# Cross-attention and top-2 mixture of experts: routing by lists of token numbers, results added to the output by accumulating DMAs

### What does this kernel compute?

```python
x = x + xattn(layernorm(x), ctx_768)     # x: 8 x 224 x 512, ctx_768: 8 x 750 x 384, float32
x = x + ffn(layernorm(x))

def ffn(x):                               # 1792 tokens, 8 experts, 2 for each token
    xf = x.reshape(N, d)
    scores = softmax(xf @ w_gate)
    weights, idx = top_k(scores, 2)
    ...                                   # a token's place in its expert: count of earlier ones
    exp_x = zeros((8, 2048, d)).at[flat_e, pos_c].add(xf[tok] * vmask)
    h = einsum('ecd,edf->ecf', exp_x, c_fc)          # 512 -> 1536
    a, g = split(h, 2)
    exp_out = einsum('ecf,efd->ecd', silu(a) * g, c_proj)   # 768 -> 512
    gathered = exp_out[flat_e, pos_c]
    return (gathered * weights).sum over the 2 experts of a token
```

### What does the change do?

`project` no longer scatters rows. It stores each normed tile once, in token order (`xn`), and the residual straight into the output. Beside them it writes lists: for each slot an entry of 8 bytes, token number and gate weight, by two indirect scatters per tile from GpSimd. The list is first filled with entries (token 0 or a running number, weight 0), and 24 further scatters from the first three tiles put tokens that an expert doesn't take, at weight 0, behind its list. The gate weights are computed in `project` now, with exponentials on ScalarE. `experts` loads for each step a list of 128 entries, GpSimd gathers the rows by it with an indirect DMA, ScalarE scales the result by the listed weight as it leaves PSUM, and GpSimd adds it to the output with an indirect DMA that accumulates. ScalarE and VectorE now split the next expert's weights, half in each of an expert's first two steps, and ScalarE starts their loads; expert 1's load moves from the end of `project` to the start of `experts`. `combine` and the zero filling of `slots` are gone. The least number of steps per expert is 3 where it was 2.

```diff
-MINSTEPS = 2
+MINSTEPS = 3
...
# project
-                sp.dma_start(dram["x2"][b], xr[b % XRS]).then_inc(x2_stored[b % XRS], 16)
+                sp.dma_start(dram["out_pq"][b], xr[b % XRS]).then_inc(x2_stored[b % XRS], 16)
+                for q in range(QT):
+                    T = b * QT + q
+                    sp.wait_ge(xn_done, T + 1)
+                    sp.dma_start(dram["xn"][T], xn[T % XNS]).then_inc(xn_stored[T % XNS], 16)
...
-            for dst, src in expert_weights(dram, stage, 1):
-                sp.dma_start(dst, src).then_inc(w1_loaded, 16)
...
-                        nc.gpsimd.indirect_dma_start(out=dram["slots"], out_offset=bass.IndirectOffsetOnAxis(ap=pos[:, j, T:T + 1], axis=0),
-                                                     in_=xn[T % XNS], in_offset=None).then_inc(scattered[T % XNS], 16)
+            def write_list(no, entry):
+                return nc.gpsimd.indirect_dma_start(out=dram["tokens"], out_offset=bass.IndirectOffsetOnAxis(ap=no, axis=0),
+                                                    in_=entry, in_offset=None)
...
+                        for e in range(E):
+                            write_list(spare_no[:, T, e:e + 1], spare_token[:, T]).then_inc(spared, 16)
...
+                        write_list(place_no[:, T, j:j + 1], token[:, T, j]).then_inc(listed, 16)
...
+            def exponentials(g):
+                act.wait_ge(top_ready, g + 1)
+                for T in groups[g]:
+                    last = nc.scalar.activation(expo[:, T % XNS], top[:, T], ACT.Exp, bias=down0[:, T:T + 1], accum_out=sums[:, T % XNS:T % XNS + 1])
+                last.then_inc(expo_done, 1)
...
# attend
-                    if s == 3:
-                        clear_slots(b)
...
# experts, SyncE
+            def body(buf, before, g, e, k):
+                sp.wait_ge(x_loaded, g * 16 + 32)
+                list_x(g + 2)
                 if before is not None:
-                    sp.wait_ge(y_done, g + 1)
-                    store(g - 1)
+                    sp.wait_ge(y_added, g * 16)
+                list_y(g)
...
# experts, GpSimd
+            def gather(g):
+                pool.wait_ge(x_listed, g * 16 + 16)
                 pool.sem_inc(passed, 1)
...
+                nc.gpsimd.indirect_dma_start(out=xg[:], out_offset=None, in_=dram["xn"].rearrange("t p d -> (t p) d"),
+                                             in_offset=bass.IndirectOffsetOnAxis(ap=x_token[:, 0:1].bitcast(U32), axis=0)).then_inc(x_loaded, 16)
+
+            def add(g):
+
+                pool.wait_ge(y_done, g + 2)
+                pool.sem_inc(passed, 1)
+                nc.gpsimd.indirect_dma_start(out=dram["out_rows"], out_offset=bass.IndirectOffsetOnAxis(ap=y_token[:, 0:1].bitcast(U32), axis=0),
+                                             in_=y[:], in_offset=None, compute_op=ALU.add).then_inc(y_added, 16)
+
+            def body(g):
+                pool.wait_ge(x_turned, g + 2)
+                pool.sem_inc(passed, 1)
+                gather(g + 2)
+                add(g - 1)
...
# experts, ScalarE
-                act.wait_ge(y_stored, g * 16 + 16)
-                nc.scalar.copy(y[:], ps_y[:]).then_inc(y_done, 1)
+                act.wait_ge(y_listed, g * 16 + 16)
+                nc.scalar.activation(y[:], ps_y[:], ACT.Copy, scale=y_token[:, 1:2]).then_inc(y_done, 1)
...
+                if k is not None and not is_last(e):
+                    half = PIECES // 2
+                    weights_high(e + 1, 1 - buf, range(k * half, (k + 1) * half))
+                    act.wait_ge(w_ready, e * PIECES + (k + 1) * half)
+                    if e + 2 < E:
+                        for dst, src in expert_half(dram, stage, e + 2, k):
+                            act.dma_start(dst, src).then_inc(w_loaded[k], 16)
...
# experts, VectorE
+                if k is not None and not is_last(e):
+                    weights_low(e + 1, 1 - buf, range(k * PIECES // 2, (k + 1) * PIECES // 2))
...
# block_kernel
-        combine(nc, dram, const)
```

More of the change, by code:

```diff
@@ L65 @@
 BLOCKS = MAXSTEPS + 3
-ROOM = E * KMAX + 3
+SLOTS = E * KMAX * STEP
+SPARE = 3
+assert SPARE * TQ >= 2 * STEP - 1
+assert TOKENS == KMAX * STEP
 OC = ID // P
@@ L414, in expert_weights, with expert_half @@
             (stage[:, FC_PIECES:PIECES, :].rearrange("p h (c d) -> p (h c) d", d=D), proj))
+def expert_half(dram, stage, e, i):
+    fc, proj = expert_weights(dram, stage, e)
+    half = PIECES // 2
+    if i == 0:
+        return ((fc[0][:, 0:half], fc[1][:, 0:half]),)
+    return ((fc[0][:, half:], fc[1][:, half:]), proj)
 def weight_piece(w1, w2, part, c):
@@ L425, in project @@
 def project(nc, dram, const):
-    ident, logits, top, stage, pos, table, w1, w2 = (const[k] for k in ("ident", "logits", "top", "stage", "pos", "table", "w1_0", "w2_0"))
-    o_loaded, o_high, o_low, out_stored, w1_loaded = (const[k] for k in ("o_loaded", "o_high", "o_low", "out_stored", "w1_loaded"))
+    ident, stage, table, w1, w2 = (const[k] for k in ("ident", "stage", "table", "w1_0", "w2_0"))
+    o_loaded, o_high, o_low, out_stored = (const[k] for k in ("o_loaded", "o_high", "o_low", "out_stored"))
     view = late_views(const)
@@ L453, in project @@
         iota = sb("iota_e", [TQ, E])
+        logits = sb("logits", [TQ, NT, E])
+        top = sb("top", [TQ, NT, 8])
+        ids = sb("ids", [TQ, NT], I32)
+        token = sb("token", [TQ, NT, 2, 2])
+        place_no = sb("place_no", [TQ, NT, 2], U32)
+        blank = sb("blank_list", [E * KMAX, STEP, 2])
+        spare_token = sb("spare_token", [TQ, SPARE, 2])
+        spare_no = sb("spare_no", [TQ, SPARE, E], U32)
+        order = sb("token_order", [TQ, SPARE])
+        beyond_no = sb("beyond_no", [TQ, SPARE, E], I32)
+        beyond = sb("beyond_list", [TQ, SPARE, E])
+        back = sb("back", [TQ, SPARE])
+        to_spare = sb("to_spare", [TQ, SPARE, E])
+        least = sb("least_slot", [TQ, SPARE, E])
+        spare = sb("spare", [TQ, QT, E])
+        spare_at = sb("spare_at", [TQ, QT, E])
+        down0 = sb("minus_top", [TQ, NT])
+        expo = sb("expo", [TQ, XNS, 8])
+        sums = sb("exp_sums", [TQ, XNS])
+        picked = sb("picked", [TQ, 2, QT, E])
+        posf = sb("posf", [TQ, 2, QT])
         thr = sb("thresholds", [1, KMAX])
@@ L500, in project @@
         ranks_read = sem("ranks_read")
-        pos_ready = sem("pos_ready")
-        scattered = [sem(f"scattered{i}") for i in range(XNS)]
+        token_ready = sem("token_ready")
+        top_ready = sem("top_ready")
+        expo_done = sem("expo_done")
+        xn_stored = [sem(f"xn_stored{i}") for i in range(XNS)]
+        blank_ready = sem("blank_ready")
+        blanked = sem("blanked")
+        spare_ready = sem("spare_ready")
+        spared = sem("spared")
+        listed = sem("listed")
         x2_stored = [sem(f"x2_stored{i}") for i in range(XRS)]
@@ L624, in _ @@
             turned_copy(B)
+            for g in range(B - 2, B + 1):
+                exponentials(g)
         @block.vector
@@ L702, in place, with unrouted @@
                 for j in range(2):
-                    last = nc.vector.tensor_tensor(picked[:, j, 0:n], hot[:, g % 3, j, 0:n], slot[:, 0:n], ALU.mult)
-                step(last)
+                    nc.vector.tensor_tensor(picked[:, j, 0:n], hot[:, g % 3, j, 0:n], slot[:, 0:n], ALU.mult)
+                step(nc.vector.tensor_tensor(token[:, t0:t1, 1, 1], token[:, t0:t1, 0, 1], expo[:, at, 1], ALU.mult))
                 step(nc.vector.tensor_reduce(posf[:, :, 0:n], picked[:, :, 0:n], AX.X, ALU.add))
-                nc.vector.tensor_copy(pos[:, :, t0:t1], posf[:, :, 0:n]).then_inc(pos_ready, 1)
+                nc.vector.tensor_copy(place_no[:, t0:t1].rearrange("p n j -> p j n"), posf[:, :, 0:n]).then_inc(token_ready, 1)
+                if t0 < SPARE:
+                    unrouted(g, t0, min(n, SPARE - t0))
+            def unrouted(g, t0, n):
+                of = slice(t0, t0 + n)
+                nc.vector.tensor_tensor(spare_at[:, 0:n], slot[:, 0:n], to_spare[:, of], ALU.add)
+                step(nc.vector.tensor_tensor(spare[:, 0:n], slot[:, 0:n], least[:, of], ALU.is_ge))
+                step(nc.vector.scalar_tensor_tensor(out=spare[:, 0:n], in0=both[:, g % 2, 0:n], scalar=1.0, in1=spare[:, 0:n],
+                                                    op0=ALU.is_lt, op1=ALU.mult))
+                step(nc.vector.tensor_tensor(spare[:, 0:n], spare[:, 0:n], spare_at[:, 0:n], ALU.mult))
+                nc.vector.tensor_tensor(spare_no[:, of], spare[:, 0:n], beyond[:, of], ALU.add).then_inc(spare_ready, 1)
             def weights_low(c):
@@ L738, in step_table @@
                 step(nc.vector.tensor_reduce(blocks[:], passed_e[:], AX.X, ALU.add))
-                step(nc.vector.tensor_tensor(table[:, 2 * E + 1:2 * E + 1 + BLOCKS], blocks[:], steps[:], ALU.add))
+                step(nc.vector.tensor_tensor(blocks[:], blocks[:], steps[:], ALU.add))
```

(132 more changed lines are left out.)

131 lines of the change are left out of this document (49 added, 82 removed).

### What does the profiler show before the change?

How to read it: one execution, slowest core, us unless ns; L and a number is a source line. 1 busy time by engine, 2 the same in 40 slices (tenths; PEclk the granted TensorE clock), 3 DMA queues, 4 the chain that set the end, 5 groups by cost and what they waited for, 6 DMA issues and landing times. The chain is left out here.

```text
span 1794.1 us, 29873 instructions
## 1 busy us (share of the span) xinstructions
PE 1643.3 (92%) x11237; PEld 1466.9 (82%) x11238; DVE 1024.5 (57%) x2318; ACT 788.9 (44%) x1802; POOL 658.9 (37%) x772
## 2 busy tenths in 40 slices
PE   6899999999999999999999999799598999999970
PEld 3799999998998998998999998677487888888760
DVE  6577777777777777677677677668421112112115
ACT  5455655665565565665656656323111112212110
POOL 4123233223223223233232232336636642745306
PEclk9899999999999999999999999899699999999995
DMA  6022022022031031031040032465543414414029
GB/s 243 1 74 60 9 72 62 9 80 62 7 88 48 7 96 40 7 104 38 6 113 23 7 94 86 152 193 172 189 141 141 146 35 146 144 37 146 33 69 296
DMA packets 121081, 155.96 MB, mean 87 GB/s; under 512 B 8480, under 2 KB 89776, under 8 KB 120928
## 3 DMA queue, kind: packets, MB, share of 16 engines
q1 hardware_dynamic: 109440, 110.89, 20.6%
q0 software_dynamic: 10944, 43.05, 6.8%
q10 hardware_dynamic: 576, 0.40, 0.1%
HBM read 93.50 MB, written 60.82 MB: 86 GB/s over the span
## 5 line engine op out<-in xcount | busy, mean ns | idle before, releaser
L1054 POOL TENSOR_TENSOR prob<-ipa_exp,rsum 112x8 f32<-112x8 f32 x128 | 26.0, 203 | 725.7 <-DVE rsum L1253 725.7
L1651 PE MATMUL ps_h<-w,x_slotsT 128*128 128x512 f32 x1152 | 278.9, 401 | 9.1 <-POOL w L1540 7.5
L1220 DVE TENSOR_TENSOR pT_l<-ps_ring,pT_h 125x448 fp32r<-125x448 f32 x384 | 237.8, 620 | 64.3 <-ACT pT_h L1107 63.6
L1651 PEld LDWEIGHTS ps_h<-w,x_slotsT 128*128 128x128 f32 x1152 | 217.8, 191 | 58.2 <-issue 8.4
L1363 PE MATMUL ps_ring<-ident,prob 112*125 112x112 f32 x1536 | 230.0, 273 | 2.0 <-DVE pT_l L1220 1.0
L1058 POOL TENSOR_SCALAR prob<-prob,rsum 112x746 f32<-112x746 f32 x256 | 228.1, 904 | 0.0
L1139 ACT ACTIVATE prob<-ps_s,nmax 112x746 f32<-112x746 f32 x256 | 226.2, 886 | 0.0
L1363 PEld LDWEIGHTS ps_ring<-ident,prob 112*125 112x125 f32 x1536 | 209.3, 190 | 6.1 <-issue 3.1
L1107 ACT CAST pT_h<-ps_ring 125x448 fp32r<-125x448 f32 x384 | 207.1, 540 | 10.1 <-PE ps_ring L1363 1.7
L1381 PE MATMUL ps_ring<-pT_h,V 125*128 125x224 f32 x768 | 182.3, 283 | 26.9 <-DVE pT_l L1220 25.8
L1341 PE MATMUL ps_ring<-ctxT_h,weights 128*128 128x376 f32 x768 | 205.3, 348 | 1.3 <-DVE ctxT_l L1202 1.3
(11 more groups left out here) (206 smaller groups left out, 3055.6 us busy)
## 6 DMA issues: line engine op xcount, KB each, us to landing
stage<-in_L_ffn_c_fc POOLq DMA_DIRECT2D x6, 3072.0 KB, 11.2
slots_scratch<-zero SPq DMA_DIRECT2D x5, 3584.0 KB, 14.7
slots_scratch<-zero SPq DMA_DIRECT2D x3, 3840.0 KB, 15.9
stage<-in_L_ffn_c_proj POOLq DMA_DIRECT2D x6, 1536.0 KB, 7.4
x_slots<-slots_scratch SPq DMA_DIRECT2D x34, 256.0 KB, 2.7
slots_scratch<-y SPq DMA_DIRECT2D x32, 256.0 KB, 2.1
oT_scratch<-oT SPq DMA_DIRECT2D x64, 112.0 KB, 2.3
weights<-oT_scratch SPq DMA_DIRECT2D x8, 896.0 KB, 5.9
```

The source lines that it names most:

```text
L1220: last = nc.vector.tensor_tensor(pT[1][at], ps[0:KC, 0:4 * TQ].rearrange("p (c n) -> p c n", c=4), pT[0][at].bitcast(F32), ALU.subtract)
L1651: mm = nc.tensor.matmul(ps_h[:, j], xT[:, a, c], W1[buf][:, m, c, j * 512:(j + 1) * 512], start=(n == 0), stop=(n == 3 * XC - 1))
```

### How fast was the old version?

| | us |
|---|---|
| median of 3 runs | 1797.91 |
| lowest, highest | 1795.72, 1797.92 |
| profiled execution, its own time | 1795.76 |
| its span in the trace | 1794.1 |
| TensorE busy in the span | 1643.3 (92%) |
| VectorE busy | 1024.5 (57%) |
| ScalarE busy | 788.9 (44%) |
| GpSimd busy | 658.9 (37%) |

### What did the forecast say?

Before the last 52 us, the prediction took the expert stage as bound by TensorE, then the combine stage as wholly on the path. Gains of 42 + 15 less 6 made 51 us, so 1747 us, between 1727 and 1776.

### Faster or slower?

The kernel now needs 1.1% less time.

The kernel after takes 1776.07 us (median, 1775.1 to 1778.65), beside 1797.3 us before (1795.72 to 1797.92). The ratio is 0.9885, 95% interval 0.9868 to 0.9903, so it is faster by 21 us. The prediction was 1747 us, between 1727 and 1776, a gain of 51. The profiled execution of the kernel after took 1776.7 us with a span of 1774.9.

The account below looks back on a forecast made before the run.

Parts of the forecast that it names:

- The end of the kernel: After the experts: the 52 us combine stage goes, a last accumulating DMA of about 10 us replaces it, 42 us gained.
- The projection: Output projection, together with the experts' first steps: added scatters, table switches, small VectorE operations and gathers meeting the weight load cost 6 us.
- the table switches: ScalarE in the projection: table switches are added, counted within the 6 us set against the gain.
- The start of the experts: TensorE's 16.5 us wait for first rows: about half goes, as list and first gather precede expert 1's weight load.
- GpSimd's weight split: Experts: TensorE's 7.5 us wait vanishes; the split moves to ScalarE and VectorE, which have room, and should cost nothing.
- a ring around the one buffer of the results: Expert steps: a 15 us accumulating DMA makes steps about 18 us, adding some 140, about 1890 us; slower overall chance 0.08.
- The zero filling: It ran beside matmuls, so its loss gives nothing.
- 42 + 15 - 6: Whole kernel: combine stage 42 us and two TensorE waits 15 us gained, less 6 us for projection and first steps: 51 us.

### Why was the prediction wrong?

The main cause: the change is faster by 21 us because the combine stage, which lay on the path with about 50 us, is gone, and by no more than 21 mainly because the 24 scatters for spare list entries made GpSimd's queue in the output projection too long. The kernel before without the combine stage took 1746.2 us beside 1795.0, 48.8 less. The kernel after without those 24 scatters and the wait for their landing took 1754.7 us beside 1776.1, some 20 less; that is still 8 us above the forecast of 1747, and the start of the experts and their steps, below, hold the rest.

**The end of the kernel: right.** The forecast took 52 us for the combine stage less 10 for the last accumulating DMA, a gain of 42 us. The traces show 44.2: from the last matmul of the experts' first product (`ps_h`) to the end it took 66.4 us before and 22.2 after, and 15.2 in the kernel before without its combine stage. So what stands in the stage's place costs 7.0 us and not 10. This chain of the kernel after shows what those 22 us hold: the addition of the last step but one, the list of the last step, its scaled copy; behind them comes the last addition, from its issue at 1769.2 to the end at 1774.9.

```profile
1753.53 4.20 PE ps_y L1756 x18
...
1760.38 4.97 DMA out<-y,y_token
...
1766.18 1.69 DMA y_token<-tokens_scratch
...
1767.89 0.70 ACT y L1668
```

**The projection: the step that failed.** The forecast put 6 us for the 24 more scatters, the table switches, the small operations and the first steps of the experts together. The projection alone cost 24.7 us (112.7 to 137.4 from its first to its last matmul). The forecast named the scatters but gave their cost no working of its own; what mattered was their place in GpSimd's order. GpSimd worked through its instructions in order, and its bias adds (x plus bias), two per batch, feed the residual on VectorE, the split of the next operand, and TensorE. Twenty-four scatters with the adds between them took 40 us, a wait for their landing 8 us, and eight list scatters 10 us, while a batch of the projection takes about 14. The bias adds of the sixth of the eight batches came at 1245.6 us, and TensorE stood 16.9 us. The number of scatters sets the loss: with none of the 24 (and no wait for them), with 24 and with 48 the stretch took 114.1, 137.4 and 168.0 us, and the wait for their landing was 8.1 and 6.4 us in the last two. Moving the two late bias adds ahead gained 7 us only, since the next batch's were then late. The table switches, also named in the forecast, cost nothing that can be measured: with 13 of 14 loads gone the kernel took 1776.1 us, as with them, and the stretch 137.2. A small part of the loss is the clock. TensorE stood from 1233.7 to 1250.6 us, and the granted clock was 0.50, the lower of its two levels (1.2 GHz), from 1240 to 1250 and 0.83 from 1250 to 1270, where before the change it was 1.00 from 1200 to 1260. These are the windows of the whole stretch, before and then after (length, then busy time of TensorE, of its weight loads, VectorE, ScalarE and GpSimd; clock, DMA share, GB/s):

```profile
1145.90:1258.60 112.70, 110.33 (x560) 86.63 (x561) 76.38 (x202) 30.55 (x43) 57.39 (x120) 0.95 0.63 204
```

```profile
1144.20:1281.60 137.40, 113.49 (x559) 88.12 (x560) 77.86 (x233) 50.41 (x79) 80.97 (x160) 0.89 0.63 158
```

TensorE was busy 3.2 us longer with the same matmuls and idle 21.5 us longer, so the slower clock is about 3 of the 24.7 us.

**The start of the experts: wrong, by reading a wait for more than it held.** The forecast halved TensorE's wait of 16.5 us for the experts' first rows, a gain of about 8, because it put the wait down to the load of expert 1's weights ahead of them. That wait began at 1268.8 us, with TensorE's last routing matmul, and ran until 1285.37. GpSimd was issuing the last row scatters until 1276 us, and SyncE waited for their landing before it issued the rows' load, at 1282.76, so that only 2.6 us of the wait lie behind that issue. Before:

```profile
1275.12 0.93 POOL L573 DMA_INDIRECT slots_scratch<-ctx_flat,pos  x1 [0.30 <-issue]
...
1282.76 4.10 SPq L1501 DMA_DIRECT2D x_slots<-slots_scratch  x2
...
1285.37 1.11 PE L1627 MATMUL ps_x<-ident,x_slots 128*128 128x128 f32 x4 [16.55 <-DMA x_slots<-slots_scratch]
```

```profile
SPq L541 <- DMA slots_scratch<-ctx_flat,pos: 19.9, 2, 17.7
```

After:

```profile
1301.71 0.94 POOL L616 DMA_INDIRECT tokens_scratch<-token,place_no  x1 [2.03 <-issue]
1304.28 6.29 SPq L1597 DMA_DIRECT2D x_token<-tokens_scratch  x2
...
1310.24 1.12 PE L1744 MATMUL ps_x<-ident,x_rows 128*128 128x128 f32 x4 [16.73 <-DMA x_rows<-xn_scratch,x_token]
```

A part of the forecast came true: from the last scatter's issue to the next stage's first load it took 7.6 us before, with the weights under way, and 2.6 after. Whether that is the weight load or the smaller scatter is not separated. But the last scatter was issued 20.1 us behind the last `ps_proj` where it had been 16.5, and from the first load to the first `ps_h` it took 8.5 us where it had been 5.1, since a list and then a gather replace one load. From the last matmul of the projection to the first of the experts' first product that makes 29.3 us before and 31.2 after: no gain of 8 us, a loss of 1.9.

**GpSimd's weight split: the wait went, its time did not.** The 7.5 us of TensorE's wait for split weights are gone, as forecast. But the experts' stretch, first to last `ps_h`, takes 439.9 us, beside 439.8. Its windows, before, after, and with the same DMA writing without accumulation:

```profile
1287.90:1727.70 439.80, 430.65 (x2001) 352.52 (x2002) 80.97 (x129) 83.64 (x158) 214.05 (x95) 0.99 0.29 101
```

```profile
1312.80:1752.70 439.90, 434.48 (x2002) 351.27 (x2003) 151.58 (x166) 143.45 (x197) 88.71 (x62) 0.99 0.42 112
```

```profile
1311.40:1744.90 433.50, 432.04 (x2001) 350.67 (x2002) 151.22 (x166) 142.59 (x197) 60.73 (x62) 0.99 0.33 114
```

TensorE's idle time fell by 3.7 us only, from 9.2 to 5.4, as 4.0 us of waits for gathered rows came in, and its busy time rose by 3.8 us for the same matmuls. The first of these is the accumulation's: without it the idle time is 1.5 us. Of the second it explains 2.4 us at most (434.5 against 432.0). The rest shows in steps that nothing disturbs. From one `ps_h` block to the next they took 13.4 to 13.7 us before, 13 of the 31 no more than 13.5, and at least 13.7 after, and without accumulation too but for the first (475 matmuls are recorded in 100 busy us before, 466 after). No run here shows why, and the split's move to VectorE and ScalarE may be the reason, so the forecast that it costs nothing is not confirmed.

The forecast had named a ring around the one buffer of the results (scaled copy, accumulating DMA, next list) as the way to a slower kernel, if the DMA took 15 us. It lands in 4.9 us, and most steps of 13.7 us have room for it. What delayed three of the steps between 1380 and 1460 us is a longer ring than the forecast's, as this chain shows. SyncE loads the list of the results only when the addition has landed, and the list of the rows after that; GpSimd issues the next addition only behind the gather by that list. Beside the loads of weights, issued at 1375.6, 1389.3, 1421.6 and 1437.4 us, these DMAs took up to 9.6 and 5.6 us, where their medians are 4.9 and 1.7:

```profile
1388.80 9.64 DMA out<-y,y_token
...
1404.58 4.83 DMA out<-y,y_token
...
1424.98 5.37 DMA x_token<-tokens_scratch
1432.44 6.48 DMA out<-y,y_token
1441.09 5.61 DMA x_token<-tokens_scratch
1447.49 3.30 DMA x_rows<-xn_scratch,x_token
```

ScalarE waited 27.3 us for the results' list in 7 of 32 steps, 8.4 of them in the last step, where the wait lies on the path to the end. Without accumulation only that last wait is left, 6.1 us, and the stretch takes 433.5 us. Five kernels that accumulate and have the same expert stage took 435.9 to 439.9, so the accumulation took back 2.4 to 6.4 of the 7.5 us.

**The zero filling: nothing that stands out, as forecast.** The time up to the projection's first matmul was 1145.9 us before and 1144.2 after, and between 1144.2 and 1153.4 in the six profiled kernels that share the attention of the kernel after; a gain of a few us would be lost in that spread.

The sum, redone with what was measured: 44.2 from the end, less 24.7 for the projection, less 1.9 between the stages, less 0.1 in the experts, and 1.7 from ahead of the projection, is 19.2 us of the span. The forecast's 42 + 15 - 6 had the first right; its 6 should have been about 25, and of its 15 nothing was left.

### What carries over to other kernels?

Before small DMAs are added to an engine that has time to spare, list what else stands in that engine's order in the same stretch, and give each of those a deadline: here 24 issues of over 1 us each delayed two bias adds of 1.3 us, and these stopped TensorE for 16.9 us. Set the burst (issues times their time) against the period of the loop, not against the busy share. And a wait in the profile starts when the waiting engine ran out of work, so look up when the DMA named as its releaser was issued before counting on that wait: of 16.5 us here, 2.6 lay behind the issue.

### What did the runs show of the hardware?

An indirect DMA that accumulates 128 rows of 2 KB in DRAM landed in 4.9 us (median), and the same without accumulation in 2.7; its issue took 1.58 and 0.99 us on GpSimd. The Trainium skill, in "Collectives: The Full Stack", section "The bandwidth ceiling: the fold count and why AG ≠ RS ≠ AR", says of ReduceScatter between cores that it is slower than a plain copy not because the addition costs cycles but because it needs two source reads. The landing times here, 1.8 to 1, agree with that in direction; which part is the second read no run here shows.

The issue of an indirect scatter took about the same on GpSimd for 112 entries of 8 bytes and for 112 rows of 2 KB (0.94 and 0.93 us at the least, and 0.3 us to the next). The landing differed: 3.1 us for the lists and 6.9 for the rows. That is not shown to be size alone, since the spare scatters, as small as the lists, took 9.1 us beside the projection's loads. The Trainium skill, in "DMA: Bandwidth & Descriptors", section "Anatomy of one DMA — SWDGE (gpsimd) path", fits a DMA from GpSimd by 2.0 us plus its bytes over 436,000 per us; an estimate from that is 2.0 us for a list and 2.5 for 229 KB of rows. The traces differ on both (3.1 and 6.9 us), and here they decide.
